# First hop, third part: the order of the gelu transposes and of the scaled rows

**Profile.** How to read it: one execution, slowest core, us unless ns; L and a number is a source line. 1 busy time by engine, 2 the same in 40 slices (tenths; PEclk the granted TensorE clock), 3 DMA queues, 4 the chain that set the end, 5 groups by cost and what they waited for, 6 DMA issues and landing times. The chain is left out here.

```text
span 4476.4 us, 48774 instructions
## 1 busy us (share of the span) xinstructions
PE 2927.3 (65%) x12128; PEld 1958.3 (44%) x12128; DVE 3477.6 (78%) x8069; ACT 2496.4 (56%) x5486; POOL 2507.9 (56%) x2300
## 2 busy tenths in 40 slices
PE   5776777777761366665554545558888887577775
PEld 3544445444440133333454544435555555344443
DVE  5999999999997766664665659957777776688886
ACT  3777777777774255553332324445656665455554
POOL 6655655555530376201776767768666661566664
PEclk9889888898885677775877765567777777665665
DMA  5776655555552666651444446622222221333331
GB/s 116 182 186 185 191 181 192 188 182 185 189 170 103 182 182 184 185 177 65 150 152 129 149 144 196 194 74 72 63 70 62 69 63 31 99 84 89 92 92 53
DMA packets 383765, 599.12 MB, mean 134 GB/s; under 512 B 124231, under 2 KB 205296, under 8 KB 383486
## 3 DMA queue, kind: packets, MB, share of 16 engines
q1 hardware_dynamic: 313726, 482.99, 35.1%
q0 software_dynamic: 69760, 113.02, 10.2%
HBM read 312.45 MB, written 287.17 MB: 134 GB/s over the span
## 5 line engine op out<-in xcount | busy, mean ns | idle before, releaser
L1551 POOL DMA_INDIRECT gs_g<-table_xw,slot_idx x588 | 594.2, 1010 | 476.4 <-issue 442.1
L900 POOL DMA_INDIRECT gs_t<-table_x,slot_idx x392 | 418.3, 1067 | 306.1 <-issue 204.4
L495 POOL DMA_INDIRECT gs<-x,src_idx x200 | 224.8, 1124 | 437.3 <-DMA xd_rows<-gd 365.1
L368 PE MATMUL ps<-ident,gs_g 128*128 128x128 f32 x588 | 134.8, 372 | 371.9 <-DMA gs_g<-table_xw,slot_idx 371.9
L1589 ACT ACTIVATE hT_g<-u_g 128x512 f32<-128x512 f32 x147 | 92.5, 629 | 498.3 <-DVE u_g L1638 498.3
L1272 POOL DMA_INDIRECT slot_idx<-node_map,src_idx x200 | 230.5, 1153 | 165.8 <-DMA slot_idx<-node_map,src_idx 69.1
L1631 DVE TENSOR_TENSOR_SCAN agg_g<-same_seg,agg_g,ps 128x512 f32<-128x512 uint8 x147 | 188.0, 1279 | 171.7 <-PE ps L368 171.3
L483 POOL DMA_INDIRECT node_map<-slot_no,end_idx x200 | 280.2, 1401 | 61.0 <-issue 60.0
L1785 POOL DMA_INDIRECT out<-x_t,end_idx x196 | 205.7, 1049 | 169.6 <-ACT x_t L339 116.9
L368 PEld LDWEIGHTS ps<-ident,gs_g 128*128 128x128 f32 x588 | 88.3, 187 | 411.2 <-issue 361.3
L495 POOL DMA_INDIRECT gd<-x,dst_idx x200 | 215.8, 1079 | 60.9 <-issue 60.3
(11 more groups left out here) (362 smaller groups left out, 10069.7 us busy)
## 6 DMA issues: line engine op xcount, KB each, us to landing
table_xw<-xw_b SPq DMA_DIRECT2D x147, 512.0 KB, 4.2
table_x<-x_b SPq DMA_DIRECT2D x98, 512.0 KB, 2.8
own_g<-table_xw SPq DMA_DIRECT2D x147, 256.0 KB, 3.7
x_in<-x SPq DMA_DIRECT2D x49, 512.0 KB
out<-hf_b SPq DMA_DIRECT2D x49, 512.0 KB, 2.8
table_xw<-xw_g SPq DMA_DIRECT2D x98, 256.0 KB, 2.3
pen_t<-pen_row SPq DMA_DIRECT2D x98, 256.0 KB, 4.1
xd_rows<-gd SPq DMA_DIRECT2D x50, 256.0 KB, 5.6
```

Of the source, the lines that this page charges most:

```text
L368: last = nc.tensor.transpose(to[0:width, j * P:(j + 1) * P], t[:, j * width:(j + 1) * width], ident[:])
L495: pool.indirect_dma_start(out=to[k % 3][:, j * D:(j + 1) * D], out_offset=None, in_=x, in_offset=bass.IndirectOffsetOnAxis(ap=of[:, n:n + ...
L900: pool.indirect_dma_start(out=self.B[L % RING][g][:, t * D:(t + 1) * D], out_offset=None, in_=table, in_offset=bass.IndirectOffsetOnAxis(a ...
L1551: pool.indirect_dma_start(out=gs[c % 6][:, j * D:(j + 1) * D], out_offset=None, in_=tables[layer], in_offset=bass.IndirectOffsetOnAxis(ap= ...
```

**Starting point.**

- time, median of 3 runs (lowest to highest): 4471.79 us (4471.39 to 4476.36)
- the profiled execution, its time and its span: 4478.09 us, 4476.4 us
- PE busy over the span: 2927.3 us (65%)
- DVE (VectorE) busy: 3477.6 us (78%)
- ACT (ScalarE) busy: 2496.4 us (56%)
- POOL (GpSimd) busy: 2507.9 us (56%)
- first and last rows of xw_b_h (L1386): 1568.7 and 2094.1 us

**Computes.**

```python
def _L0_gnn_ref(x, edge_index, W, att_src, att_dst, bias, gamma, beta):
    ...
    msg = h[src] * alpha[:, :, None]
    out = jax.ops.segment_sum(msg, dst, num_segments=n).reshape(n, H * C) + bias
    f = jax.nn.gelu(out, approximate=False)
    mu = jnp.mean(f, axis=-1, keepdims=True)
    var = jnp.var(f, axis=-1, keepdims=True)
    f = (f - mu) / jnp.sqrt(var + LN_EPS) * gamma + beta
    return f + x
...
x = _layernorm(x + _L0_gnn_ref(x, edge_index, ...), axis=-1)
# second layer, first lines
    h = x @ W_in + b_in
    for i in range(Ws.shape[0]):
        xw = h @ Ws[i]
        msg = xw[src] * norm[:, None]
```

**Patch.** PE turns the gelu (the transposes into T_G) before the second half's rows of xw instead of after them. ScalarE takes the first half's rows of xw out between the first and the second normalisation instead of after the second; the second half's stay last. No instruction is added or taken away.

```diff
@@ block.tensor
                     if live(n):
                         own_product(n, 1)
-                    if live(c):
-                        xw_rows(c, 1)
                     for h in range(2):
                         if live(t):
                             pe.wait_ge(S("gelu"), 2 * t + h + 1)
...
                                 last = nc.tensor.transpose(T_G[h][:, j * P:(j + 1) * P], cols[:, j, :], ident[:])
                             last.then_inc(S("g_ps"), 1)
+                    if live(c):
+                        xw_rows(c, 1)
 
             @block.scalar
             def _(act):
+                def scaled_rows(c, h):
+                    act.wait_ge(S("xw_ps"), 2 * c + h + 1)
+                    if h == 0 and c >= 3:
+                        landed(act, "xw_out", 3, c - 3)
+                    for j in range(SUB):
+                        k = (2 * c + h) * SUB + j
+                        last = nc.scalar.activation(blocks(xw_b[c % 3])(4 * h + j), blocks(T_W)(j), ACT.Copy, scale=dis4[:, k:k + 1])
+                    last.then_inc(S("xw"), 1)
+
...
                             last.then_inc(S("normed"), 1)
+                    if live(c):
+                        scaled_rows(c, 0)
                     for h in range(2):
                         if live(t - 2):
...
                             last.then_inc(S("x1"), 1)
-                    for h in range(2):
-                        if live(c):
-                            act.wait_ge(S("xw_ps"), 2 * c + h + 1)
-                            if h == 0 and c >= 3:
-                                landed(act, "xw_out", 3, c - 3)
-                            for j in range(SUB):
-                                k = (2 * c + h) * SUB + j
-                                last = nc.scalar.activation(blocks(xw_b[c % 3])(4 * h + j), blocks(T_W)(j), ACT.Copy, scale=dis4[:, k:k + 1])
-                            last.then_inc(S("xw"), 1)
+                    if live(c):
+                        scaled_rows(c, 1)
```

**Estimate beforehand.** A ring over all three engines was taken to close the 22.67 us round, leaving VectorE's own work afterwards. From 4471.8 us, 125 to 130 us less up to 5 us of new waits gave 4346 us, range 4332 to 4375.

**Effect.**

| | before | after |
|---|---|---|
| time, median of 4 runs (lowest to highest) | 4471.63 us (4471.39 to 4476.36) | 4332.92 us (4329.79 to 4338.03) |
| profiled execution, span | 4476.4 us | 4328.1 us |
| DVE busy over the span | 3477.6 us | 3475.1 us |

A forecast was written before the change was run, and what follows sets the result against it.

The forecast's parts named there:

- Ready before VectorE comes: Steady round: gelu transposes done by about 1817.5 us, before VectorE comes at 1819.2; the whole 5.89 us wait goes.
- What remains is VectorE's own round: Steady round after the change: 22.67 us less 5.89, about 16.8 us; ScalarE's 11.6 and PE's 13.9 us fit.
- PE's second half no longer waits for the first: Rows of xw on PE: ScalarE frees them at about 1817.1 instead of 1820.0, so the 170.3 us wait shrinks.
- late loads at a DMA share of 0.82 as a way to the other side: Loads in the stage: late at 0.82 DMA share, round stays 22.7 us, end about 4483 us; chance of slower 0.01.
- the other, that PE's rows ahead of the transposes run late: PE before the gelu turn: late rows keep the round at 22.7 us, end about 4483 us; chance of slower 0.01.
- 22 rounds by 5.7 to 5.9 us, less up to 5 us for new small waits: Pipeline stage of 25 chunk pairs: 125 to 130 us saved, less up to 5 us, from 4471.8 us.

**Why the prediction was right, and what it mis-sized.**

The main cause: PE, which runs its program in order, had the gelu's transposes standing behind the second half's rows of xw, and these had to wait until ScalarE had done both normalisations and taken the first half's rows out of their PSUM bank. VectorE's statistics of the gelu waited for the transposes 129.6 us in all. The change put the transposes first. That wait is gone, and the steady round (from one write of the scales nm_h, which release ScalarE's first normalisation, to the next) fell from 22.75 to 16.63 us. Moving only PE's transposes took the kernel from 4472.4 to 4352.8 us, 119.6 us less, where the whole change took 138.7 us off.

- **Ready before VectorE comes.** The prediction put the end of the gelu's transposes 4.65 us after the scales, ahead of VectorE, so that the whole wait would go. It was 4.36 us, and VectorE arrived at 6.29 us. Right.
- **What remains is VectorE's own round.** Forecast 16.8 us, measured 16.63. In the changed kernel, one more copy of 1.06 us on ScalarE in each round left the time at 4331.6 us, and one more operation of 0.68 us on VectorE raised it to 4351.1 us. Right, with one addition: VectorE's round holds a wait of 2.27 us for the first normalisation, which the change does not touch (52.3 us before, 52.5 after).
- **PE's second half no longer waits for the first.** The prediction had this wait shrink because ScalarE takes the first half's rows out earlier. It fell from 170.3 to 8.8 us. Right, but this is not where most of the gain is: with only ScalarE's order changed the kernel took 4399.5 us, and VectorE still waited 60.8 us for the gelu's transposes.
- **No new wait from transfers.** The prediction named late loads at a DMA share of 0.82 as a way to the other side. The share was 0.82, and PE, ScalarE and VectorE waited for no transfer in the stage. That way fell, and so did the other, that PE's rows ahead of the transposes run late: the transposes ended 1.93 us before VectorE came.
- **The sum was too small.** The forecast was 4346 us, and 4332.9 us was measured, 13 us lower and only 0.9 us above the low end of the range (4332 to 4375 us): this term and the next both erred to the same side. The term "22 rounds by 5.7 to 5.9 us, less up to 5 us for new small waits" measured 134.8 us: 6.12 us on average in 21 rounds and 6.19 in the last. The idle time before the gelu's statistics in these rounds was 131.0 us, the time that they themselves fill fell by 2.2 us (33.1 to 30.9 us), and 1.6 us are spread over VectorE's other instructions. No new wait took anything back.
- **A term was left out.** The drain, the last rounds in which no pair has a gelu any more, went from 36.6 to 29.5 us, 7.1 us. It is ScalarE's order that shortens it: with that alone it took 29.4 us (granted clock 0.69), with PE's order alone 39.8 us (0.54). That order lets PE's second half run beside the second normalisation. Part of the 7.1 us goes with the granted clock, which was 0.50 in the drain of the kernel before and 0.70 after. In the changed kernel with one more operation on VectorE the clock was 0.50 as well, and the drain took 34.4 us; with one more copy on ScalarE it was 0.61 and took 30.8 us. An estimate from these single records gives some 2 us to the order and some 5 us to the clock; how the clock falls in other runs is not shown.

134.77 and 7.08 us, less 2.13 us by which the stage's 4th round started later in the trace after, are 139.7 us, beside 138.7 us measured on the medians. The two profiled executions differ by 148.3 us; the other 8.6 us lie behind the stage, where the same program took 2370 to 2382 us over the six traces, so an agreement to 1 us is partly luck.

The two parts do not add up: 119.6 and 72.8 us alone, 138.7 together. Both shorten the same wait of 5.9 us. PE's order removes it all. ScalarE's order removes 3 us of it and, once PE's order stands, is worth 19.9 us for other reasons. With PE's order alone ScalarE still waits for PE between its two halves of rows (101.8 us in the stage, up to 4.23 us at a time; 109.5 us before, where the long round had room for it). So it comes late to the scales in many rounds, and VectorE's wait for the first normalisation is 63.3 us in place of 52.5. In the traces the lateness costs 7.8 us in the rounds and 10.3 us in the drain.

The waits closed into a ring (VectorE's scales, ScalarE's round, PE's second half and transposes, VectorE's statistics), and it also ran through the one PSUM bank that both halves of xw share. A second bank for them might have opened it as well; this was not tried, and the kernel's eight banks are all in use.

The Trainium skill, "Perfetto Trace Analysis", section "Optimization Strategy", advises to take the gaps on the engine that matters within its own regime, find what blocks it, and make that dependency start sooner. The trace agrees: over the whole span VectorE is busy 78% before and 80% after, which tells little, while the one gap of 5.9 us per round named the instruction to move.

**What to carry to other kernels.**

In a software pipeline an engine's queue is in order, so an instruction that another engine waits for should not stand behind one that needs a late result of the round. Look for a wait in which the releaser's engine was itself waiting for a third, and follow the ring. When two edits shorten one wait, price them alone and together, and price the drain of the pipeline as a term of its own.

**What the runs showed of the hardware.**

PE's busy time in a round depends on its granted clock, which is at one of its two levels, 1.2 or 2.4 GHz, at a time. In the kernel before, after 7.36 us of idle PE, the bias product of two passes took 2.04 us and the window from 1820.10 to 1824.30 us has the clock at 0.50; from 1831 to 1836 us, after other matmuls, it took 1.12 us at 1.00. The shorter round raised the mean clock in the stage from 0.72 to 0.78, yet the same product took 2.07 us in one round of the changed kernel (at 1751.82 us) and 1.09 us in the next:

```profile
1768.48 1.09 PE L1306 MATMUL ps<-bias_row,ones 1*128 1x512 f32 x2 [0.31 <-ACT xw_b_h L1347]
```

(timeline of the kernel after; ahead of the transposes PE had idled 2.16 us in the first of the two rounds and 1.77 us in the second). In the steady round this costs nothing that shows: the round from 1631.27 us took 16.60 us at a clock of 0.90 and the one from 1747.53 us 16.67 us at 0.69, while PE was busy 12.23 and 14.51 us. In the drain, where PE and ScalarE take turns, it decides some 5 us of the time, by the estimate above. The Trainium skill, "TensorE: Matmul & The Clock Gate", section "Part 1: The HAM clock gate (the "warmup" mystery)", says that the throttled clock is the default state and that activity releases it. The slow product behind the 7.36 us of idle agrees; why two nearly equal rounds fall on different sides was not tried.
